# Routing and expert weights of a token-id expert layer moved into the layer ahead of it, and its tile loop written out for 19 tiles

### What is the reference?

```python
def _L0_xattn_ref(hidden_states, token_ids, Wg, Wu, Wd):
    tokens_per_expert = VOCAB // E          # VOCAB = 25000, E = 4
    tid = jnp.clip(token_ids, 0, VOCAB - 1)
    expert_ids = jnp.minimum(tid // tokens_per_expert, E - 1)
    out = jnp.zeros_like(hidden_states)
    for e in range(E):
        g = jax.nn.silu(jnp.einsum('bsd,fd->bsf', hidden_states, Wg[e]))
        u = jnp.einsum('bsd,fd->bsf', hidden_states, Wu[e])
        y = jnp.einsum('bsf,df->bsd', g * u, Wd[e])
        out = jnp.where((expert_ids == e)[..., None], y, out)
    return out
...
    x = _layernorm(x + _L0_attn_ref(x, ...), axis=-1)
    x = _layernorm(x + _L0_xattn_ref(x, itok_BxS_13_99985, ctx_2048, ctx_2048, ctx_2048), axis=-1)
```

### Which lines change?

Stage A gets the routing: its GpSimd queue loads the token ids and the constants at the very start, TensorE makes the two counting products behind the first product of the recurrence, VectorE keeps the counts after the first convolution and works out the slots in pass 0, GpSimd issues the 16 scatters in pass 0, and the table is read back between passes 1 and 2. The buffers of `ctx` now lie in the expert weights' own tensor, which is held across both stages, and the 4 MB of weights are loaded into it once `ctx` is quantised, at the start of the last pass. Stage B loads only the identity. It is written out without loops for 19 tiles, one expert register load for each tile in place of two, with four buffers of gathered rows, sums and outputs; the sum is made from the gathered rows themselves, so the copying DMA is gone, and the gather of tile n + 4 waits for the transpose and the sum of tile n. The index copies ahead of each gather and scatter are gone too.

```diff
-def rglru_layer(nc, d, x1, c_scale, c_quant):
+def rglru_layer(nc, d, x1, c_scale, c_quant, route):
...
-        c = [sb(f"c{j}", [P, KD * D]) for j in (0, 1)]
-        big, cq = sb("big", [P, KD * D]), sb("cq", [P, KD * D], BF16)
+        w_b, who, row, tile_expert = route
+        c = [w_b[:, j].rearrange("p k n -> p (k n)") for j in (0, 1)]
+        big, cq = w_b[:, 2].rearrange("p k n -> p (k n)"), sb("cq", [P, KD * D], BF16)
...
+        gathered_tokens, fill_ready, filled, onehot_ready, counted, counts_kept, slot_ready, scattered, who_in, w_b_in, row_ready = (
+            sem(n) for n in ("gathered_tokens", "fill_ready", "filled", "onehot_ready", "counted", "counts_kept", "slot_ready", "scattered",
+                             "who_in", "w_b_in", "row_ready"))
...
+            sp.wait_ge(fill_ready, 1)
+            sp.dma_start(table.rearrange("(p t) o -> p (t o)", p=P), fill[:]).then_inc(filled, 16)
...
+                    sp.wait_ge(scattered, 16 * T)
+                    sp.dma_start(who[:], table.rearrange("(p t) o -> p (t o)", p=P)).then_inc(who_in, 16)
             store_c(3)
+            sp.dma_start(w_b[:], d["ctxT"].rearrange("e (k p) f -> p e k f", p=P)).then_inc(w_b_in, 16)
             sp.wait_ge(x1_ready, 4 * B)
             sp.dma_start(x1[TOKENS - S:TOKENS, :].rearrange("(t p) n -> p t n", p=P), y[:]).then_inc(out_done, 16)
+            sp.wait_ge(w_b_in, 16)
+            sp.wait_ge(row_ready, 1)
             sp.wait_ge(out_done, 16 * B)
             sp.wait_ge(c_stored, 16 * B)
 
         @block.gpsimd
...
+            for t, n in ((tok, "tokens"), (before, "before"), (ones, "ones"), (myself, "myself")):
+                pool.dma_start(t[:], d[n]).then_inc(gathered_tokens, 16)
+            pool.dma_start(count_up[:], d["count_up"][:, 0:TILES_B + 1]).then_inc(gathered_tokens, 16)
+            nc.gpsimd.memset(fill[:], NO_TOKEN).then_inc(fill_ready, 1)
             nc.gpsimd.memset(power[:], -0.5).then_inc(pool_step, 1)
...
+                    pool.wait_ge(filled, 16)
+                    pool.wait_ge(slot_ready, 1)
+                    for c in range(T):
+                        pool.indirect_dma_start(table, bass.IndirectOffsetOnAxis(ap=slot[:, c:c + 1], axis=0),
+                                                myself[:, c:c + 1], None).then_inc(scattered, 16)
...
+                if b == 0:
+
+                    pe.wait_ge(counts_kept, 1)
...
             right(0)
+            pe.wait_ge(onehot_ready, 1)
+            nc.tensor.matmul(ps[:, 5, 0:E * T], before[:], onehot[:].rearrange("p e t -> p (e t)"), start=True, stop=True)
+            nc.tensor.matmul(ps[:, 6, 0:E * T], ones[:], onehot[:].rearrange("p e t -> p (e t)"), start=True,
+                             stop=True).then_inc(counted, 1)
             pe.wait_ge(w_in, 16 * 5)
...
+            dve.wait_ge(gathered_tokens, 16 * 5)
+            steps.after(nc.vector.tensor_copy(tokf[:], tok[:]))
+            nc.vector.memset(at_least[:, 0, :], 1.0)
+            nc.vector.memset(at_least[:, E, :], 0.0)
+            for e in range(1, E):
+                last = nc.vector.tensor_scalar(at_least[:, e, :], tokf[:], float(e * (VOCAB // E)), None, ALU.is_ge)
+            steps.after(last)
+            nc.vector.tensor_tensor(onehot[:], at_least[:, 0:E, :], at_least[:, 1:E + 1, :],
+                                    ALU.subtract).then_inc(onehot_ready, 1)
             dve.wait_ge(vec_in, 16)
...
+            def keep_counts():
+                dve.wait_ge(counted, 1)
+                steps.after(nc.vector.tensor_copy(in_tile[:].rearrange("p e t -> p (e t)"), ps[:, 5, 0:E * T]))
+                nc.vector.tensor_copy(of_tile[:].rearrange("p e t -> p (e t)"), ps[:, 6, 0:E * T]).then_inc(counts_kept, 1)
+
+            def slots_of_tokens():
+                dve.wait_ge(counts_kept, 1)
+                for e in range(E):
+                    last = nc.vector.tensor_tensor_scan(incl[:, e, :], ones[:, 0:T], of_tile[:, e, :], 0.0, ALU.mult, ALU.add)
+                steps.after(last)
+                steps.after(nc.vector.tensor_scalar(counts[:], incl[:, :, T - 1], float(P - 1), None, ALU.add))
+                steps.after(nc.vector.tensor_copy(countsi[:], counts[:]))
+                steps.after(nc.vector.tensor_scalar(countsi[:], countsi[:], 7, None, ALU.logical_shift_right))
...
+                nc.vector.scalar_tensor_tensor(out=slot[:], in0=slot[:], scalar=float(TILES_B + 1), in1=quot[:],
+                                               op0=ALU.mult, op1=ALU.add).then_inc(slot_ready, 1)
+
+                steps.after(nc.vector.tensor_scalar(tilef[:], count_up[:, 0:TILES_B], cumtiles[:, 0:1], None, ALU.is_ge))
+                for e in range(1, E - 1):
+                    steps.after(nc.vector.scalar_tensor_tensor(out=tilef[:], in0=count_up[:, 0:TILES_B],
+                                                               scalar=cumtiles[:, e:e + 1], in1=tilef[:],
+                                                               op0=ALU.is_ge, op1=ALU.add))
+                steps.after(nc.vector.tensor_copy(tile_expert[:], tilef[:]))
+
+            def rows_of_tokens():
+                dve.wait_ge(who_in, 16)
+                nc.vector.tensor_scalar(row[:], who[:], float(TOKENS - 1), None, ALU.min).then_inc(row_ready, 1)
 
             def one_pass(b, more):
...
                 if b == 0:
                     see_c()
+                    slots_of_tokens()
                 elif b == 1:
                     c_scales()
                     quantise_c(0)
...
                 elif b == 2:
                     quantise_c(2)
                     quantise_c(3)
+                else:
+                    rows_of_tokens()
...
+            keep_counts()
...
-TILES_B = TILES + EXPERTS_B
...
+TILES_B = TILES + EXPERTS_B - 1
+
+
+def tokenid_expert_layer(nc, d, x1, x2, route):
...
+        E, AHEAD = EXPERTS_B, 4
+        w, who, row, tile_expert = route
+        ident, power = sb("ident", [P, P]), sb("power", [P, 1])
+        xg = [sb(f"xg{j}", [P, D]) for j in range(AHEAD)]
+        res, y = ([sb(f"{n}{j}", [P, D]) for j in range(AHEAD)] for n in ("res", "y"))
...
+            def gather(n):
+                if n >= AHEAD:
+
+                    pool.wait_ge(x_turned, n - AHEAD + 1)
+                    pool.wait_ge(sum_ready, n - AHEAD + 1)
+                pool.indirect_dma_start(xg[n % AHEAD][:], None, x1,
+                                        bass.IndirectOffsetOnAxis(ap=row[:, n:n + 1], axis=0)).then_inc(gathered[n % AHEAD], 16)
+
+            def scatter(n):
+                pool.wait_ge(y_ready, n + 1)
+                pool.indirect_dma_start(x2, bass.IndirectOffsetOnAxis(ap=who[:, n:n + 1], axis=0), y[n % AHEAD][:], None,
+                                        bounds_check=last_token, oob_is_err=False).then_inc(stored[n % AHEAD], 16)
+
+            def inverse_deviation(n):
+                pool.wait_ge(var_ready, n + 1)
+                if n == 0:
+                    pool.wait_ge(power_ready, 1)
+                nc.gpsimd.tensor_tensor(rstd[:, n:n + 1], mv[:, n, 1:2], power[:], ALU.pow).then_inc(rstd_ready, 1)
+
+            for n in range(AHEAD):
+                gather(n)
+            nc.gpsimd.memset(power[:], -0.5).then_inc(power_ready, 1)
+            for n in range(TILES_B):
+                inverse_deviation(n)
+                if n + AHEAD < TILES_B:
+                    gather(n + AHEAD)
+                if n >= 1:
+                    scatter(n - 1)
+            scatter(TILES_B - 1)
+            for j in range(AHEAD):
+                pool.wait_ge(stored[j], 16 * ((TILES_B - 1 - j) // AHEAD + 1))
...
+            for n in range(TILES_B + 1):
+                if n >= 1:
+                    keep_hT(n - 1)
+                if n < TILES_B:
+                    squares(n)
...
+            def turn_x(n):
+                pe.wait_ge(gathered[n % AHEAD], 16 * (n // AHEAD + 1))
+                if n >= 2:
+
+                    pe.wait_ge(xT_ready, n - 1)
...
+            pe.wait_ge(ident_in, 16)
+            e_now = expert(0)
+            turn_x(0)
+            for n in range(TILES_B + 1):
+                if n + 1 < TILES_B:
+                    e_next = expert(n + 1)
+                    turn_x(n + 1)
+                if n >= 1:
+                    turn_h(n - 1)
+                if n < TILES_B:
+                    first_product(n, e_now)
+                if n >= 1:
+                    second_product(n - 1, e_before)
+                e_before, e_now = e_now, e_next
 
...
+            def moments(n):
+                dve.wait_ge(product2, n + 1)
+                nc.vector.scalar_tensor_tensor(out=res[n % AHEAD][:], in0=ps[:, 6 + n % 2, :], scalar=0.5, in1=xg[n % AHEAD][:],
+                                               op0=ALU.mult, op1=ALU.add).then_inc(sum_ready, 1)
+                dve.wait_ge(sum_ready, n + 1)
+                steps.after(nc.vector.bn_stats(stats[:], res[n % AHEAD][:]))
```

(143 more changed lines are left out.)

208 lines of the change are left out of this document (14 added, 194 removed).

### What did one profiled run look like?

One profiled execution on the slowest core, in us unless ns is written; L12 is line 12 of the kernel. 1 busy time (PEld: TensorE's weight loads), 2 busy tenths in 40 slices (PEclk: granted clock), 3 DMA queues, 4 the chain that ended last, 5 costly groups with the idle time before them and its releaser, 6 DMA issues. The chain is left out here.

```text
span 2831.9 us, 30397 instructions
## 1 busy us (share of the span) xinstructions
PE 2301.1 (81%) x10090; PEld 1047.1 (37%) x10093; DVE 1423.2 (50%) x3199; ACT 647.9 (23%) x1122; POOL 737.2 (26%) x1084
## 2 busy tenths in 40 slices
PE   8999972886899999746899997337988988769990
PEld 3344331443444444323444443112333333334540
DVE  4987862332451221464666665574566655422225
ACT  2121120111101222012444443122323232002222
POOL 0010002331441110642433334261111111051115
PEclk9999986998799999878999998668999999889995
DMA  6012002222404765647344431322000000142226
GB/s 240 5 47 89 25 12 91 72 83 104 180 2 141 258 249 213 178 124 203 85 91 109 90 96 39 120 86 86 2 1 16 16 23 16 36 151 85 89 85 185
DMA packets 117728, 270.74 MB, mean 96 GB/s; under 512 B 19678, under 2 KB 43870, under 8 KB 110431
## 3 DMA queue, kind: packets, MB, share of 16 engines
q1 hardware_dynamic: 92654, 206.60, 23.0%
q0 software_dynamic: 20336, 54.08, 6.5%
q10 hardware_dynamic: 4608, 8.39, 0.8%
HBM read 200.70 MB, written 63.54 MB: 93 GB/s over the span
## 5 line engine op out<-in xcount | busy, mean ns | idle before, releaser
L1887 DVE CUSTOM_DVE_ANT_0 D_scores<-D_ps,D_mask 128x256 f32<-128x256 f32 (+1 forms) x512 | 174.1, 387 | 79.3 <-PE D_ps L1783 75.9
L1634 POOL TENSOR_SCALAR_AFFINE_SELECT D_probs<-D_probs 128x256 f32<-128x256 f32 x256 | 106.8, 423 | 296.0 <-ACT D_probs L1692 295.6
L1692 ACT ACTIVATE D_probs<-D_ps 128x512 f32<-128x512 f32 (+1 forms) x256 | 125.4, 543 | 158.1 <-PE D_ps L1805 158.1
L1164 PE MATMUL C_ps<-C_down_shared,C_hs 128*128 128x512 f32 x256 | 122.8, 630 | 34.8 <-DVE C_hs L1328 22.3
L2809 DVE TENSOR_REDUCE F_neg_max<-F_ps 128x4 f32<-128x2048 f32 (+1 forms) x64 | 94.0, 1490 | 113.5 <-PE F_ps L2704 104.7
L3222 PE MATMUL G_ps<-G_gate_up,G_xgT 128*128 x304 | 137.5, 595 | 0.0
L1152 PE MATMUL C_ps<-C_xT,C_up_shared 128*128 128x512 f32 x256 | 119.4, 605 | 6.9 <-issue 6.9
L1152 PE MATMUL C_ps<-C_xT,C_gate_shared 128*128 128x512 f32 x256 | 117.3, 597 | 5.5 <-issue 4.9
L2567 ACT ACTIVATE F_probs<-F_ps 128x1536 f32<-128x1536 f32 (+1 forms) x48 | 76.4, 1592 | 197.5 <-PE F_ps L2720 197.5
L297 PE MATMUL A_ps<-A_wo,A_h 128*128 128x512 f32 x160 | 86.9, 695 | 34.7 <-DVE A_h L407 34.7
L2470 POOL TENSOR_SCALAR_AFFINE_SELECT F_probs<-F_probs 128x512 f32<-128x512 f32 x64 | 41.6, 663 | 223.5 <-ACT F_probs L2567 223.5
(11 more groups left out here) (435 smaller groups left out, 4610.5 us busy)
## 6 DMA issues: line engine op xcount, KB each, us to landing
C_ring<-moe_experts_dram SPq DMA_DIRECT2D x32, 1536.0 KB, 7.7
qk_parts<-D_parts SPq DMA_DIRECT2D x32, 384.0 KB, 2.5
choice_rows<-G_y SPq DMA_DIRECT2D x38, 256.0 KB, 2.0
A_c<-ctx_dram SPq DMA_DIRECT2D x8, 1024.0 KB, 9.0
slot_rows<-C_y ACTq DMA_DIRECT2D x32, 256.0 KB, 7.6
D_q_stack<-qk_parts SPq DMA_DIRECT2D x16, 384.0 KB, 4.8
D_k_stack<-qk_parts SPq DMA_DIRECT2D x16, 384.0 KB, 7.7
B_res<-B_xg SPq DMA_DIRECT2D x20, 256.0 KB, 2.3
```

The source lines that it names most:

```text
L1164: last = nc.tensor.matmul(ps[:, 2 + c % 2, :], hs[:, m, i * P:(i + 1) * P], down_shared[:, s * KF + m, :], start=(m == 0), stop=(m == KF - 1))
L1634: last = nc.gpsimd.affine_select(now[:, :, 0:P], now[:, :, 0:P], [[0, 2], [1, P]], ALU.is_ge, 0.0, base=0, channel_multiplier=-1)
L1692: nc.scalar.activation(probs[at % 2][:, 2 * pair:2 * pair + 2, 0:w], ps[:, 4 + unit % 3, :].rearrange("p (h q) -> p h q", h=2)[:, :, 0:w], ...
L1887: last = nc.vector.tensor_tensor_reduce(scores[:, u % 2, h, first:256], ps[:, 2 + u % 2, h * 256 + first:(h + 1) * 256], mask32[:, 0, 0, f ...
```

### How long did it take before?

| What | us |
|---|---|
| Time, median of 3 | 2838.95 (2831.68 to 2843.58) |
| The profiled execution | 2833.63, span 2831.9 |
| PE busy in the span | 2301.1 (81%) |
| DVE busy | 1423.2 (50%) |
| ACT busy | 647.9 (23%) |
| POOL busy | 737.2 (26%) |

### What was expected?

TensorE was taken to bound the second stage's tiles, with barriers putting the stage on the path. From 2838.95 us, less 35.5 for routing and 28 for tiles, plus 5 for the first stage, came 2780 us, range 2762 to 2797.

### What happened to the run time?

New time over old: 0.974, so faster.

| What | before | after |
|---|---|---|
| Time, median of 4 runs each, us | 2835.31 (2825.23 to 2843.58) | 2761.87 (2758.60 to 2766.93) |
| Ratio, with its 95% interval | | 0.974 (0.9715 to 0.9765) |
| Span of the profiled execution | 2831.9 | 2756.5 |
| PE busy | 2301.1 (81%) | 2277.5 (83%) |
| Start of stage B to start of stage C | 240.12 | 168.29 |

The account below looks back on a forecast made before the run.

Parts of the forecast that it names:

- The routing ahead of the first tile goes, 35.5 us: Start of the second stage: with table and weights ready, its first gather is issued as the stage begins, saving about 35.5 us.
- The tiles bring 28 us: Second stage's tiles: 187.35 us for 20 tiles becomes 159.5 us with 19, a gain of 28 us.
- the tile's cost on TensorE: Second stage's tiles: 187.35 x 0.88 / 20 = 8.2 us a tile at TensorE's busy share; 19 take 156.5 us.
- filling and draining: Second stage's tiles: some 3 us of filling and draining stay beside the 156.5 us of the 19 tiles.
- Two buffers and the copying DMA made the waits, and four gathers ahead end them: Second stage's tiles: 20.4 us of TensorE's idle time, waits for gathers, should end with four gathers ahead.
- TensorE could fall to half clock once its gaps are gone: Second stage's tiles: strongest way to be slower; their 156.5 us double, giving 2936 us; chance of slower 0.01.
- The first stage pays 5 us: First stage: moved VectorE routing delays pass 0 in part and constants' loads compete with the first weights; 5 us charged.

### Why was the prediction right in its direction and too small in its size?

The forecast was 2780 us, a gain of 59 us on the 2838.95 us then known; the kernel took 2761.87 us, 0.1 below the range's end of 2762, and gained 73.4 on the median before of 2835.31. The measured outcome has one main cause in two halves, both in the second stage, which went from 240.12 to 168.29 us: the routing and the weights no longer stand ahead of its tiles (34.7 us up to the first transposes), and TensorE no longer waits for gathered rows, in one tile fewer (35.0 us). With the new tiles alone and the routing left in the stage, the stage took 204.80 us and the kernel 2807.4.

The terms of the forecast add up to a gain of 58.5 us, and the spans differ by 75.4. The 16.9 us between them are the third stage (8.0), the tiles (7.0), the edge behind them (2.2) and the first stage (1.3), less 0.9 of the routing and 0.7 behind the third stage. So two steps failed: the tiles were undersized, and the third stage, which the forecast left out, didn't stay as it was.

1. *The routing ahead of the first tile goes, 35.5 us.* Held: from the stage's start to the first transposes it took 39.38 us before and 4.73 after, 34.65 less. The stage's first gather went out 1.15 us after its start.

2. *The tiles bring 28 us.* The mechanism was right and the size was off: they brought 35.0, from 187.35 to 152.34. TensorE is their bound, and the 20.4 us of waits for gathers ended. The term that was mis-sized is the tile's cost on TensorE, 8.2 us. It was the busy share of a quick stretch (35.15 of 40 us) times the mean tile of the whole stage (9.4 us). But in that stretch a tile took 9.17 us (two tiles from 569.07 to 587.41), and a row's busy time includes a modelled end that the next instruction covers when it follows at once. Measured is 7.74 us from one first product to the next, so 19 tiles cost 147.1 and not 156.5 us; filling and draining took 5.3 and not 3. The step could have been taken from the trace before, as an estimate: eight product rows, 3.60 us long, are followed by the next eight after 3.44 (565.63 to 569.07), and a set of transposes by the products after 0.44 (565.19 to 565.63); two of each make 7.8.

3. *Two buffers and the copying DMA made the waits, and four gathers ahead end them.* Right, and shown: with the old buffering put back in the written-out 19-tile code the tiles took 172.0 us, 19.7 more, and the kernel 2784.4 us; with three buffers and no copy they took 298.5 us, and the kernel 2922.8. Of the 35.0 us that the tiles gained, 19.7 are thus the buffering, an estimated 7.7 the tile fewer, and the other 7.6 the loop, the register loads and the index copies, which no run took apart. Why four and not three: a gather can go out when the sum and the inverse deviation of a tile are done, 2.71 us after TensorE finished that tile's last product, and its rows are used 3.46 us after that (599.05, 601.76 and 605.22 with three buffers). With three buffers TensorE wants them at once, and waits 6.17 us; with four it wants them one tile, 7.74 us, later, which leaves a margin of about 1.6 us. The Trainium skill (DMA: Bandwidth & Descriptors, Anatomy of one DMA - SWDGE (gpsimd) path) gives a DMA issued from GpSimd a fixed part of about 2.0 us beside its bytes, which makes an estimate of 2.6 us for the 256 KB of a gather. The trace has 3.46 us from the start of the gather's issue, which takes 1.01 us of them, to the use of its rows.

4. *TensorE could fall to half clock once its gaps are gone.* This way to be slower didn't come: the granted clock was 0.98 over the tiles. It came with longer gaps and not with shorter ones, at 0.81 over the tiles with three buffers.

5. *The first stage pays 5 us, by arithmetic on VectorE that delays pass 0 and by loads that compete with the first weights.* The size was near (3.7), and only one of the two reasons held. The slot arithmetic and the 16 scatters, in pass 0, cost almost nothing: the first stage was 2.1 us late before they began and 2.2 us after. VectorE was busy 42.1 of 52 us from 60 to 112 us, the stretch that the forecast looked at, but just ahead of it it rested 18.91 us, and the arithmetic ran in that rest (51.82 to 56.86). The lag stands in the rows as the first input landing 0.85 us later, beside the constants' loads, TensorE's first products running 0.85 us longer, and the two counting products (0.4 us). Another 1.2 us lies in the barrier at the stage's end: 7.79 to 7.80 us from the last store to the next stage in the four traces with the routing there, 6.58 to 6.67 in the three without. Nine semaphores more are cleared there, and in the second stage, with 24 fewer, that edge became 2.2 us shorter (11.22 us against 13.39 from the last product on; 13.09 with the new tiles and the routing left there); that they are the reason was argued and not tested.

6. *Nothing was forecast for the third stage, whose code is the same.* That is the largest single part of the miss: it became 8.0 us shorter, and with its old length the kernel would have taken about 2770 us, inside the range. That gain was luck as far as the forecast goes. The whole difference lies ahead of the stage's first gather of expert rows, which is issued 154.28 us into the stage before (at 847.64) and 146.34 after (at 771.57); 423.6 us remain in both. And 6.4 us of it lie ahead of the shared experts' first products, which start 34.85 us into the stage before and 28.48 after. There the granted clock is at work: over the first 30 us of the stage it was 0.57 before and 0.81 after, and the first router products took 7.09 us before and 3.79 after. But it is not a simple matter of clock or rest: with products whose results nothing uses filling TensorE's rest ahead of the stage, the kernel before ran them in 3.79 us too and reached the shared products at 28.99 us, and the stage still lasted 577.1 us against 577.9. The time was lost again in a stretch where TensorE's products come one at a time, with pauses for which the profile shows no cause: 18.2 us of pauses against 11.8.

The size of this effect has to be read against how much the same code varies. Over seven traces of kernels with this third stage, from more than one chip, it lasted from 569.9 to 582.4 us, and all that is behind it from 1560.6 to 1569.4; the kernel before alone took from 2825.2 to 2848.2 us in its runs. On the other side, the kernel whose trace has the longest third stage, the one with the new tiles and the routing left in the second stage, took 2806.6 to 2811.4 us in four runs, so it isn't clear that this is chance of single executions. What sets the stage's length stays open; the change landed at the favourable end. The Trainium skill (TensorE: Matmul & The Clock Gate, Part 1: The HAM clock gate) says that one kernel shows different numbers of slow products from run to run, by the phase of the clock gate when the kernel starts. In the seven traces the first router products take 7.09 us in four and 3.79 in three, two of these with the unused products ahead; no kernel has two traces, so a change from run to run is not shown here.

### What carries over to other kernels?

Take the floor of a pipelined tile from the distance between equal instructions of consecutive tiles in a stretch where nothing waits, never from a busy share in one window times a mean from another. Routing that depends on inputs alone can go into an earlier stage: look there for the rest of an engine that it fits in, row by row and not by a busy share, and for its price in the first transfers and the barrier. Count, in tiles, how far ahead a gather is issued against what it waits for: with three buffers the same code lost 146 us over its tiles, and with four TensorE waited for no gather once it had started, so that a fifth, which wasn't run, should have nothing to win. And give the stages that a change doesn't touch a range of their own in the forecast: here the same code behind the change varied by 12.5 us in one stage from trace to trace.

### What did the runs show of the hardware?

A wait of 6 us in each tile cost 1.5 times its length: 100.1 us of waits brought 46.5 us of further busy time for the same products, at a mean granted clock of 0.81 in place of 0.98. Waits of 0.6 to 1.8 us in a tile, as in the kernel before, left it at 1.00 (from 560 to 600 us).

In all seven traces TensorE has a stretch of 22 to 24 us in the third stage, 53 to 62 us into it, in which products of 128x512 and of 128x64 come one at a time with 10 to 15 pauses of 10.7 to 18.2 us in all that the profile puts down to nothing.

16 float32 products of 128x512, which leave two rows each in the trace, took 13.90 us, 0.87 each; a filler sized by one row of 0.43 is twice too long.
